# Cross attention: the per-unit bias moved from VectorE to GpSimd, the reciprocals issued earlier, the output projection cut in two

## The diff under test

GpSimd now computes the bias of each unit, in 128 written-out instructions ahead of its work on the expert weights of the second layer; VectorE's row maximum waits for the bias of four units before. The reciprocal of the row sums is a step of its own (`divisors`), issued three units ahead of the product that uses it and waiting for the exponentials only. The two halves of the output projection are issued in two successive units, h = 11 and 12, and the addition to X follows the row maximum of h = 12. The turn of the second half is at h = 9 instead of 8 on TensorE, and its scaled copy is issued behind the exponential of h = 7 instead of 8 on ScalarE.

```diff
--- before.py
+++ after.py
@@ -807,11 +807,11 @@
                     pe.wait_ge(xo_ready, t * 2 + (k + 1))
                     tr(bank(6 + k)[:, P:2 * P], orow[:, k * P:(k + 1) * P], ident).then_inc(xoT_done, 1)

-                def project(t):
+                def project(t, k):
                     pe.wait_ge(xoT_ready, t * 2 + 2)
-                    for k in range(KB):
-                        last = mm(bank(7)[:, D:2 * D], oT[:, k, :], wp1[:, k, :], start=(k == 0), stop=(k == 1))
-                    last.then_inc(xp_done, 1)
+                    last = mm(bank(7)[:, D:2 * D], oT[:, k, :], wp1[:, k, :], start=(k == 0), stop=(k == 1))
+                    if k:
+                        last.then_inc(xp_done, 1)

                 def tile(t, n, first):
                     for h in range(H):
@@ -822,10 +822,10 @@
                             weigh(t - 1, h - LAG + H)
                         if h == 1 and not first:
                             turn_out(t - 1, 0)
-                        if h == 8 and not first:
+                        if h == 9 and not first:
                             turn_out(t - 1, 1)
-                        if h == 11 and not first:
-                            project(t - 1)
+                        if h in (11, 12) and not first:
+                            project(t - 1, h - 11)

                 each_tile(pe, tile)
                 for h in range(H - LAG, H):
@@ -833,7 +833,8 @@
                     if h == H - LAG + 1:
                         turn_out(B - 1, 0)
                 turn_out(B - 1, 1)
-                project(B - 1)
+                for k in range(KB):
+                    project(B - 1, k)

             convolution()
             causal_attention()
@@ -1094,7 +1095,7 @@
                     soft(t, n, h)
                     if h == 1 and not first:
                         o_scaled(t - 1, 0)
-                    if h == 8 and not first:
+                    if h == 7 and not first:
                         o_scaled(t - 1, 1)

             each_tile(act, tile)
@@ -1507,24 +1508,22 @@
             def peak(t, n, h):
                 u = t * H + h
                 dve.wait_ge(l_done, u + 1)
+                if not (isinstance(u, int) and u < 4):
+                    dve.wait_ge(nb_ready, u - 3)
                 at = logit_bank(n, h)
                 red(peaks[:, h % 4:h % 4 + 1], psum[:, at:at + 2, :].rearrange("p a n -> p (a n)"),
                     AX.X, ALU.max, negate=True).then_inc(peak_found, 1)

-            def bias(t, h):
-                u = t * H + h
-                dve.wait_ge(peak_found, u + 1)
-                if not (isinstance(u, int) and u < 4):
-                    dve.wait_ge(x_done, u - 3)
-                ts(nbias[:, h % 4:h % 4 + 1], peaks[:, h % 4:h % 4 + 1],
-                   qs[:, u:u + 1] if isinstance(u, int) else qs[:, bass.ds(u, 1)], LN255, ALU.mult, ALU.add)\
-                    .then_inc(nb_ready, 1)
+            def divisors(t, k):
+
+                dve.wait_ge(x_done, t * H + (8 * k + 8))
+                tick(nc.vector.reciprocal(rden[:, 8 * k:8 * k + 8], SUM[:, t * H + 8 * k:t * H + 8 * k + 8]
+                     if isinstance(t, int) else SUM[:, bass.ds(t * H + 8 * k, 8)]))

             def scale_rows(t, k):

                 dve.wait_ge(xv_done, t * H + (8 * k + 8))
-                link(nc.vector.reciprocal(rden[:, 8 * k:8 * k + 8], SUM[:, t * H + 8 * k:t * H + 8 * k + 8]
-                     if isinstance(t, int) else SUM[:, bass.ds(t * H + 8 * k, 8)]))
+                chain.rest()
                 if not (isinstance(t, int) and t == 0):

                     dve.wait_ge(xoT_done, t * 2 + (k - 1))
@@ -1540,12 +1539,15 @@
             def tile(t, n, first):
                 for h in range(H):
                     peak(t, n, h)
-                    bias(t, h)
+                    if h == 11:
+                        divisors(t, 0)
                     if h == 14:
                         scale_rows(t, 0)
+                    if h == 3 and not first:
+                        divisors(t - 1, 1)
                     if h == 6 and not first:
                         scale_rows(t - 1, 1)
-                    if h == 11 and not first:
+                    if h == 12 and not first:
                         add_out(t - 1)

             tile(0, 0, True)
@@ -1559,6 +1561,7 @@
             tile(B - 1, B - 1, False)

             statistics(0)
+            divisors(B - 1, 1)
             scale_rows(B - 1, 1)
             normal_rows(0, L)
             add_out(B - 1)
@@ -1660,6 +1663,17 @@
             pool.wait_ge(rows_ready, 32)
             tt(X[:, :, :], X[:, :, :], bc(bpt[:, :], B, 0), ALU.add).then_inc(bias_added, 1)

+            def bias(t, h):
+                u = t * H + h
+                pool.wait_ge(peak_found, u + 1)
+                if u >= 4:
+                    pool.wait_ge(x_done, u - 3)
+                nc.gpsimd.tensor_scalar(nbias[:, h % 4:h % 4 + 1], peaks[:, h % 4:h % 4 + 1], qs[:, u:u + 1], LN255,
+                                        ALU.mult, ALU.add).then_inc(nb_ready, 1)
+
+            for t in range(B):
+                for h in range(H):
+                    bias(t, h)
             pool.wait_ge(down_done, 2 * FT0)
             split_experts(1, FT1)
```

## The program it belongs to

```
q = fq_sym((x @ Wq + bq) * scale, axis=-1)      # 127 steps a row
k = fq_sym(cond @ Wk + bk, axis=-1)
v = fq_sym(cond @ Wv + bv, axis=tokens)
attn = softmax(q @ k.T)                          # per head: 1024 x 1024
attn = clip(round(attn / (max(attn) / 255)), 0, 255) * (max(attn) / 255)
out  = (attn @ v).reshape(B, N, C) @ Wp + bp
x    = x + tanh(g) * out
```

## Baseline

| | |
|---|---|
| measured, median of 3 | 889.19 us |
| profiled execution | 887.37 us, span 885.0 us |
| first and last exponential (ScalarE, L1082) start | 448.4 and 653.1 us |
| busy over the whole span | PE 766.8 us, DVE 656.2 us, ACT 362.2 us, POOL 220.9 us |
| row maximum, L1511, 128x1024, x128 | 155.6 us, mean 1,216 ns |
| exponential, L1082, 128x1024, x128 | 154.1 us, mean 1,204 ns; ScalarE idle before it 38.4 us, 34.0 us of it for the bias (L1519) |
| read of the accumulated sum behind each exponential | median 191 ns |
| logits matmul, L788, x256 | 126.9 us, mean 599 ns; PE idle before it 42.8 us, 38.8 us of it for the exponential |
| transpose by DMA, x128 | 3.4 us to landing |
| a unit's 8 products (L802) and a turn of the output (L808), timeline at 587.60 and 587.86 us | 0.41 and 0.45 us |
| pieces of L813 on the chain of waits, one a tile, start | 486.69, 513.22, 539.76, 566.56, 592.87, 619.16 and 644.22 us |

### Profiler output for the unedited kernel

How to read it: one execution, slowest core, us unless ns; L and a number is a source line. 1 busy time by engine, 2 the same in 40 slices (tenths; PEclk the granted TensorE clock), 3 DMA queues, 4 the chain that set the end, 5 groups by cost and what they waited for, 6 DMA issues and landing times.

```text
span 885.0 us, 14115 instructions
## 1 busy us (share of the span) xinstructions
PE 766.8 (87%) x4534; PEld 544.9 (62%) x4534; DVE 656.2 (74%) x1188; ACT 362.2 (41%) x627; POOL 220.9 (25%) x220
## 2 busy tenths in 40 slices
PE   3997799998789999997668877787866999999997
PEld 1345466666668888886523433443445888888886
DVE  4996567675577777777779888888976666666665
ACT  2122233333422232222598787878863211211210
POOL 3750031240014344431500000000000344444440
PEclk9999699998589999999765555555556999999999
DMA  8200000000101111110069999888961011111111
GB/s 297 77 0 1 0 1 1 0 1 1 61 3 52 36 53 36 36 54 1 1 117 170 160 158 158 156 166 157 159 130 61 19 53 36 53 36 53 36 36 48
DMA packets 149043, 59.14 MB, mean 67 GB/s; under 512 B 137617, under 2 KB 143121, under 8 KB 149009
## 3 DMA queue, kind: packets, MB, share of 16 engines
q1 hardware_dynamic: 147904, 58.38, 30.5%
q10 hardware_dynamic: 1104, 0.34, 0.2%
HBM read 24.09 MB, written 1.05 MB: 28 GB/s over the span
## 4 chain that ended last, share of the span: by engine, by line
PE 61%; DVE 21%; issue 7%; ACT 4%; DMA 4%; DVEq 1%; POOL 0%; ACTq 0%; SPq 0%; POOLq 0%
PE psum L651 25%; PE psum L696 12%; DVE peaks L1511 11%; DMA area<-CT 3%; PE psum L788 2%; PE psum L687 2%; PE psum L487 2%; PE psum L813 2%; PE psum L523 2%; PE psum L574 2%; PE psum L488 2%; PE psum L490 2%; DMA keys<-in_conv 1%; PE psum L417 1%; PE psum L544 1%
## 5 line engine op out<-in xcount | busy, mean ns | idle before, releaser
L1635 POOL TENSOR_TENSOR wm_hi<-wm,unit 128x512 fp32r<-128x512 f32 x78 | 67.9, 871 | 482.0 <-PE psum L651 350.9
L1082 ACT ACTIVATE CT<-psum,nbias,qs 128x1024 int16<-128x1024 f32 x128 | 154.1, 1204 | 38.4 <-DVE nbias L1519 34.0
L788 PE MATMUL psum<-keys,area 96*128 96x512 bf16 x256 | 126.9, 599 | 42.8 <-ACT CT L1082 38.8
L1511 DVE TENSOR_REDUCE peaks<-psum 128x1 f32<-128x1024 f32 x128 | 155.6, 1216 | 8.9 <-PE psum L788 8.2
L651 PE MATMUL psum<-HT_hi,wm_hi 128*128 128x512 f32 x312 | 126.8, 406 | 0.2 <-ACT area L1038 0.2
L651 PE MATMUL psum<-HT_lo,wm_hi 128*128 128x512 f32 x312 | 124.9, 400 | 0.0
L651 PE MATMUL psum<-HT_hi,wm_lo 128*128 128x512 f32 x312 | 124.1, 398 | 0.0
L1038 ACT ACTIVATE area<-psum 128x512 f32<-128x512 f32 x78 | 46.4, 595 | 176.5 <-PE psum L651 176.5
L1416 DVE TENSOR_TENSOR area<-psum,area 128x512 f32<-128x512 f32 x78 | 53.9, 692 | 86.8 <-PE psum L651 64.9
L696 PE MATMUL psum<-wm_hi,hid_hi 128*128 128x256 f32 x312 | 101.6, 326 | 1.7 <-DVE hid_lo L1424 1.7
L802 PEld LDWEIGHTS psum<-VI,area 128*128 128x128 f16 x1024 | 56.7, 114 | 69.6 <-issue 61.7
(11 more groups left out here) (201 smaller groups left out, 1201.6 us busy)
## 6 DMA issues: line engine op xcount, KB each, us to landing
wm<-in_moe SPq DMA_DIRECT2D x39, 384.0 KB, 3.1
area<-CT SPq DMA_TRANSPOSE x128, 3.4
X<-in_x SPq DMA_DIRECT2D x1, 1024.0 KB, 8.2
CT<-in_ctxT SPq DMA_DIRECT2D x1, 1024.0 KB, 10.7
keys<-in_conv SPq DMA_DIRECT2D x1, 1024.0 KB, 13.9
out<-X SPq DMA_DIRECT2D x4, 256.0 KB, 2.2
rows<-in_rows SPq DMA_DIRECT2D x1, 792.0 KB, 12.8
wqkv<-in_wqkv SPq DMA_DIRECT2D x1, 768.0 KB, 8.7
```

The lines of the kernel that those rows point to most:

```text
L788: last = mm(bank(logit_bank(n, h) + c), QS[:, u, :] if isinstance(u, int) else QS[:, bass.ds(u, 1), :].rearrange("p a c -> p (a c)"), KS[: ...
L1082: f(e16[:, h % 4, :], psum[:, at:at + 2, :].rearrange("p a n -> p (a n)"), ACT.Exp, bias=nbias[:, h % 4:h % 4 + 1], scale=qs[:, u:u + 1] i ...
L1511: red(peaks[:, h % 4:h % 4 + 1], psum[:, at:at + 2, :].rearrange("p a n -> p (a n)"), AX.X, ALU.max, negate=True).then_inc(peak_found, 1)
L1635: tt(wm_hi[:, slot, columns_], wm[:, slot, columns_], bass.AP(unit, 0, [[1, P], [0, n_]]), ALU.mult)\
```

## Timing with the edit

Change in run time: -1.7%.

The changed kernel takes 873.46 us in the median of four runs (872.78 to 874.96), against 888.42 us for the kernel before in the same runs (887.08 to 889.40). The ratio is 0.9831, with a 95% interval of 0.9819 to 0.9844: 15 us less. The profiled execution has a span of 871.0 us, against 885.0 us.

A forecast was written before the change was run, and what follows sets the result against it. VectorE was taken to bound cross attention, with ScalarE, the transposes and the PSUM ring close behind. Per loop tile, gains of 1 and 0.5 us less a 0.3 us wait, net 1.2, over six tiles gave 882 us, range 873 to 891.

The forecast's parts named there:

- That VectorE set the pace: Cross attention, 207 us: VectorE, busy 183.74 us, sets the pace; successive biases in the loop stand 1.48 us apart.
- The ring's length: Three PSUM pairs passing through exponential, logits, row maximum and bias: about 4.2 us for three units with GpSimd, 1.40 a unit.
- worst case: GpSimd's bias with both handoffs costs 1 us instead of 0.5: ring about 4.75 us, kernel about 894 us.
- What the freed VectorE gives: Loop tiles of 26.5 us: the bias removed and the earlier reciprocal give 1 us more a tile.
- ScalarE's bound: Each unit on ScalarE: 1.20 us for an exponential and 0.19 us for its sum, a bound of 1.40 us.
- The limit of the transposes: Cross attention: at the DMA's full share, 177 GB/s, the traffic takes 189 us; at most 18 us can be won.
- The start of the stage: Ahead of cross attention: no gain was forecast; of the moved weight split, only that it ends before the experts need it.
- The projection in two: Output projection in the loop, holding TensorE 2.05 us at once: in two pieces it loses 0.5 us less a tile.
- The copy that waits for its turn: ScalarE's second copy, behind exponential 7, needs the turn behind logits 9: ScalarE waits 0.3 us a loop tile.
- The sum: Net 1.2 us for each of six loop tiles, written-out tiles nothing: 889.2 - 7.2 is 882 us.

## Afterwards

### Why the direction was right and the size too small

**The main cause.** The kernel became 15 us faster, 12 of them in the loop, mainly because VectorE, the busiest engine of the 128 units, lost in each of them the bias of 0.21 us and the gap around it (together 0.26 us, the period of 1.48 us less the row maximum of 1.22 us). A further 2.4 us came from GpSimd's weight split, which moved behind the biases. With only the bias moved to GpSimd, and the split behind it, the kernel took 873.24 us; with the whole change 873.46 us; with VectorE computing each bias as well, for nobody, 884.54 us. The loop's six tiles took 158.55 us before, 146.57 after, 145.30 with the move alone and 156.59 with VectorE's needless biases.

**That VectorE set the pace, right.** The forecast said so from its busy time and from biases 1.48 us apart. A bias that VectorE computes for nobody, beside GpSimd's, shows it: the loop lost 10.0 of its 12.0 us again, though that bias is on no chain of data. It loads VectorE a little more than the old one did (row maxima 1.54 us apart), so it shows the cause and not its exact size.

**The ring's length, right.** It was estimated at 4.2 us for three units with GpSimd in it; a lap of exponential, logits, row maximum and bias took 4.23 us in the loop, and in the written-out tiles 4.04 us. GpSimd's bias took 264 ns, less than the estimated 350 ns, which had been drawn from products of 256 and 512 columns; that the sum still came out is in part luck, as the other steps took about 0.1 us more than was allowed. The forecast's worst case, 1 us with the handoffs, did not come: from the end of the row maximum at 575.07 us to the exponential at 575.56 us it is 0.5 us.

**What the freed VectorE gives, the step that failed.** The term that was too small is this one. The forecast gave the bias and the earlier reciprocal 1 us a loop tile; the bias alone gave 2.2 us. It took 1.40 us a unit for ScalarE's bound, the sum of the exponential's 1.20 us and the 0.19 us of reading its sum. Free of the wait, ScalarE starts exponentials 1.18 to 1.20 us apart, as the two overlap with their neighbours. So the engines can catch up after each interruption (a copy, a projection, a scaled product), up to what the ring allows: 37 of the 96 intervals in the loop are under 1.35 us, where before none was. Before, work that VectorE had besides the row maxima and biases (scaled products, reciprocals, the addition) came on top of its pace: it stood idle for only 8.9 us ahead of its 128 row maxima, and now for 37.6 us. An estimate from these traces divides the 2.2 us: 16 units at 1.41 instead of 1.48 us give 1.1 us, about what the forecast booked. What a tile took beyond its 16 undisturbed units was 2.7 us before (26.4 less 23.7) and is 1.7 us with the bias alone moved (24.2 less 22.6); beside the 0.5 us for the projection and the 0.3 us for ScalarE's wait, the forecast had no term for this second part.

**The limit of the transposes, wrong as a reason.** The forecast took 177 GB/s at full DMA share for a ceiling, and from it a gain of at most 18 us in the stage and none in the written-out tiles. It is no ceiling: in the same stretch, 450 to 465 us, the changed kernel moves 185 GB/s. The loop now runs at 174 GB/s and a share of 0.98, and looks full. With half of every transpose left out the share fell to 0.48 and the loop from 146.57 to 146.08 us. A queue that looks full did not hold the kernel. For the written-out tiles the forecast of no gain was nearly right: they gave 0.53 and 0.29 us, and 0.7 and 0.9 us more with the half transposes, so there the transposes do cost a little.

**The start of the stage, missed.** The forecast looked at the late weight split only for whether the experts would wait for it; they did not. It did not ask what the split had run beside. GpSimd did not do all of the split after the units in the kernel before: the first two weight tiles came ahead of them, from 422.5 us on, beside VectorE's preparation of the queries: two copies took 1.87 us that take 0.63 us now, and GpSimd's own subtraction of 128x512 took 2.12 us there and 1.27 us a few microseconds later. The first exponential starts 2.4 us earlier, which is a sixth of the gain. With the split put back ahead of the biases the first exponential was at 448.90 us again and the kernel took 877.50 us. The Trainium skill, SBUF — State Buffer, section "SBUF: two separate sides", says that VectorE and GpSimd share one pair of ports as an exclusive lock: a GpSimd instruction and a VectorE instruction in a two-port mode (or one with two SBUF inputs, if GpSimd reads SBUF) keep each other out, and the first to start holds the pair to its end. The trace agrees that each slows the other in copies of SBUF to SBUF (1.87 against 0.63 us) and in GpSimd's subtraction; that it is a lock and not a shared rate, no run here shows. The row maximum, which reads PSUM, kept its length with GpSimd's bias in every unit: 1,216 ns before, 1,220 ns after.

**The projection in two, too large.** It was to give 0.5 us a loop tile. Alone it gave 0.2 us and a ratio of 0.9991 (0.9977 to 1.0005), no difference. TensorE's block falls from 2.05 us to two of 1.20 us, so it is not shorter in sum. In the trace of the two pieces alone the longest interval between exponentials, 2.8 us once a tile, turned into two of about 2.0 us.

**The copy that waits for its turn, right in size.** ScalarE was to wait 0.3 us a tile for the turn behind the logits of h = 9. The trace has five such waits, 1.9 us in total, four of them, 1.6 us, in the six loop tiles. It may be why the whole change's loop is 1.3 us longer than that of the bias alone; no run took it out.

**The sum.** Forecast were 7.2 us in the loop and nothing elsewhere, 882 us. The spans show 12.0 us in the loop, 2.4 us at the start, 0.8 us in the written-out tiles and 1.2 us lost behind the stage, 14.0 us.

### What to carry to other kernels

Take small dependent operations off the engine that sets the pace, even to a slower engine: the bias takes 264 ns on GpSimd against 214 ns on VectorE, and the loop of 96 units falls from 158.6 to 145.3 us with this move alone, since the engine also loses the gaps of waiting for its own result and can then catch up after every interruption. Take an engine's floor from starts of neighbours with no wait between them, not from the sum of their lengths, and a DMA share near one as no proof of a limit until a run with less traffic is faster. When work moves in time, look at what it ran beside before, not only at who will wait for it later.

### What the runs showed that was not expected

- The read of an exponential's sum costs ScalarE no time of its own: exponentials of 1.20 us, each with a read of 0.19 us, started 1.18 to 1.20 us apart.
- Half of the transposes' traffic (174 to 87 GB/s) changed the loop's time by 0.5 us in 146.
- GpSimd's elementwise work cost VectorE's copies of 128x768 in bf16 three times their time (two took 1.87 to 2.42 us instead of 0.63 us). The roundings of 128x1024 took 0.98 to 1.64 us instead of 0.69 us.
